# A relu and a diagonal product shared out between VectorE, ScalarE and GpSimd in one stage of a long kernel

**Trace summary.** One profiled execution on the slowest core, in us unless ns is written; L12 is line 12 of the kernel. 1 busy time (PEld: TensorE's weight loads), 2 busy tenths in 40 slices (PEclk: granted clock), 3 DMA queues, 4 the chain that ended last, 5 costly groups with the idle time before them and its releaser, 6 DMA issues. The chain is left out here.

```text
span 2417.3 us, 31211 instructions
## 1 busy us (share of the span) xinstructions
PE 2084.9 (86%) x8844; PEld 1220.9 (51%) x8844; DVE 1995.6 (83%) x5164; ACT 1763.9 (73%) x2341; POOL 1445.7 (60%) x1324
## 2 busy tenths in 40 slices
PE   6578988989888889989889898888888895799996
PEld 3234544544444444445444454444444552499982
DVE  7379999998998999999999989999994597733337
ACT  2288898888988988988988889899992542233346
POOL 3567986886877877879868868788776000000001
PEclk9779999999999999999989999999999997799996
DMA  2331221221211211212212212112112100103011
GB/s 70 130 72 38 50 57 23 59 57 25 61 43 38 62 43 40 57 38 51 57 23 60 57 25 59 42 39 52 34 23 54 30 0 6 33 1 81 1 46 35
DMA packets 221584, 107.16 MB, mean 44 GB/s; under 512 B 187733, under 2 KB 217485, under 8 KB 219978
## 3 DMA queue, kind: packets, MB, share of 16 engines
q1 hardware_dynamic: 221138, 104.52, 17.6%
q0 software_dynamic: 112, 0.53, 0.1%
q10 hardware_dynamic: 168, 0.12, 0.0%
HBM read 74.90 MB, written 30.21 MB: 43 GB/s over the span
## 5 line engine op out<-in xcount | busy, mean ns | idle before, releaser
L517 PE MATMUL n_ps_s<-s_u,s_tri 128*128 128x384 f32 (+1 forms) x2240 | 986.0, 529 | 137.8 <-DVE s_u L821 136.3
L821 DVE SCALAR_TENSOR_TENSOR s_u<-s_phi,n_bc,n_ps_s 128x192 f32<-128x192 f32 x2336 | 852.1, 405 | 88.9 <-PE n_ps_s L517 88.9
L811 DVE SCALAR_TENSOR_TENSOR s_u<-s_u,n_bc,n_ps_x 127x192 f32<-127x192 f32 x2336 | 852.8, 406 | 6.7 <-ACT s_u L605 5.4
L713 POOL TENSOR_TENSOR n_half<-s_u 127x384 f32<-127x384 f32 x584 | 582.0, 1003 | 260.2 <-DVE s_u L821 246.4
L588 ACT ACTIVATE s_phi<-n_ps_z 128x512 f32<-128x512 f32 x876 | 502.0, 586 | 71.8 <-PE n_ps_z L480 69.3
L517 PEld LDWEIGHTS n_ps_s<-s_u,s_tri 128*128 128x128 f32 (+1 forms) x2240 | 356.0, 197 | 372.7 <-issue 201.1
L600 ACT ACTIVATE s_u<-s_phi,s_eps 127x1024 f32<-127x1024 f32 x438 | 503.2, 1149 | 24.9 <-DVE s_u L811 11.1
L605 ACT ACTIVATE s_u<-s_u 127x1024 f32<-127x1024 f32 x438 | 459.7, 1050 | 4.6
L480 PE MATMUL n_ps_z<-n_ad,n_z 96*128 96x256 bf16 (+3 forms) x1848 | 357.1, 289 | 46.7 <-ACT s_phi L588 29.7
L480 PEld LDWEIGHTS n_ps_z<-n_ad,n_z 96*128 96x128 bf16 (+3 forms) x1848 | 165.8, 102 | 395.6 <-issue 152.2
L717 POOL TENSOR_TENSOR n_half<-n_half 127x384 f32<-127x384 f32 x292 | 315.5, 1081 | 22.9
(11 more groups left out here) (206 smaller groups left out, 2375.4 us busy)
## 6 DMA issues: line engine op xcount, KB each, us to landing
n_z<-zc_scratch SPq DMA_DIRECT2D x876, 47.6 KB, 2.5
zc_scratch<-n_parts SPq DMA_DIRECT2D x54, 381.0 KB, 3.2
n_xg<-xi_scratch SPq DMA_DIRECT2D x14, 762.0 KB, 4.5
s_tw<-in_tw SPq DMA_DIRECT2D x8, 648.0 KB, 4.8
xi_scratch<-s_phi SPq DMA_DIRECT2D x3, 1152.0 KB, 4.2
xi_scratch<-s_u SPq DMA_DIRECT2D x3, 1152.0 KB, 8.3
p_ti<-in_ti SPq DMA_DIRECT2D x8, 432.0 KB, 3.8
s_low<-in_x SPq DMA_DIRECT2D x2, 864.0 KB, 8.6
```

The lines of the kernel that those rows point to most:

```text
L517: nc.tensor.matmul(ps_s[0:ROWS + 1, i % 3, 0:2 * E], tri[0:n, :], xs[0:n, j % B, p * 2 * E:(p + 1) * 2 * E], start=True, stop=True).then_i ...
L713: p_.tensor_tensor(half[:, min(i, 1), :], x[:, 0:2 * E], x[:, 2 * E:4 * E], ALU.add).then_inc(halved, 1)
L811: ins = v_.scalar_tensor_tensor(by_gd(xs[0:ROWS, j % B, n * E:(n + 1) * E]), by_state(gs[0:ROWS, j % 2, :], n), scalar(j, ROWS, 0, n), by_ ...
L821: ins = v_.scalar_tensor_tensor(by_gd(xs[0:ROWS + 1, j % B, n * E:(n + 1) * E]), by_state(phi[0:ROWS + 1, j % PR, :], n), scalar(j, ROWS + ...
```

**Timings so far.**

- median of 3 runs: 2423.18 us (2420.19 to 2425.49)
- profiled execution, its own time: 2419.17 us
- its span: 2417.3 us
- busy, share of the span: PE 86%, DVE 83%, ACT 73%, POOL 60%
- mean granted TensorE clock: 0.934 of full speed
- PE and DVE in the projection (L1384, L1396): PE first starts at 2078.2 us, DVE runs from 2079.82 to 2111.12 us

**Computes.**

```python
h = jnp.einsum('bnc,hc->bnh', x, w1)
h = jax.nn.relu(_bn(h, bn1_gamma, bn1_beta, bn1_mean, bn1_var))
X = jnp.fft.fft(h, axis=1, norm='ortho')
rd = jnp.diagonal(r)
idg = jnp.diagonal(i)
xr = jax.nn.relu(X.real * rd - X.imag * idg + rb)
xi = jax.nn.relu(X.imag * rd + X.real * idg + ib)
y = jnp.fft.ifft(xr + 1j * xi, axis=1, norm='ortho').real.astype(jnp.float32)
```

**Change tried.** For banks i with i % 3 != 2 (16 of 24) the product with the imaginary diagonal leaves VectorE. VectorE still writes the real product for every bank, and both for the other 8. For the 16, ScalarE waits for VectorE's read of the bank, then writes the relu to a contiguous SBUF buffer (a ring of 4), and GpSimd multiplies it by the diagonal into `s.hi` at the stride of 48. TensorE's refill of a bank, and the bias step at the end, wait for the new semaphores too.

```diff
+        relu = sb("a_relu", [C, 4, 2, E])
+        rectified, imag_done = sem("a_rectified"), sem("a_imag_done")
         block = ctx.enter_context(nc.Block())
+        n_b = W // 2
+        by_pool = lambda i: i % 3 != 2
+        given = [sum(map(by_pool, range(i))) for i in range(n_b + 1)]
+        real_part, imag_part = (lambda i, dst=dst: dst[:, :, 2 * i:2 * i + 2].rearrange("p e w -> p w e") for dst in (s.hr, s.hi))
+        factor = lambda q: diag[:, q, :].unsqueeze(1).to_broadcast([C, 2, E])
 
         @block.tensor
         def _(pe):
@@
                 if w % 2 == 0 and i >= 8:
-                    pe.wait_ge(h_evac, 2 * (i - 7))
+                    pe.wait_ge(h_evac, 2 * (i - 7) - given[i - 7])
+                    pe.wait_ge(rectified, given[i - 7])
@@
+        @block.scalar
+        def _(act):
+            for i in filter(by_pool, range(n_b)):
+                act.wait_ge(h_evac, 2 * i - given[i] + 1)
+                if given[i] >= 4:
+                    act.wait_ge(imag_done, given[i] - 3)
+                nc.scalar.activation(relu[:, given[i] % 4], ps[:, i % 8, 0:2 * E].rearrange("p (w e) -> p w e", w=2),
+                                     ACT.Relu).then_inc(rectified, 1)
+
+        @block.gpsimd
+        def _(pool):
+            for i in filter(by_pool, range(n_b)):
+                pool.wait_ge(rectified, given[i] + 1)
+                nc.gpsimd.tensor_tensor(imag_part(i), relu[:, given[i] % 4], factor(1), ALU.mult).then_inc(imag_done, 1)
+            pool.wait_ge(imag_done, given[n_b])
+
         @block.vector
         def _(dve):
             v_ = nc.vector
-            for i in range(W // 2):
+            for i in range(n_b):
                 dve.wait_ge(h_mm, i + 1)
                 src = ps[:, i % 8, 0:2 * E].rearrange("p (w e) -> p w e", w=2)
-                for q, dst in enumerate((s.hr, s.hi)):
-                    v_.scalar_tensor_tensor(dst[:, :, 2 * i:2 * i + 2].rearrange("p e w -> p w e"), src, 0.0,
-                                            diag[:, q, :].unsqueeze(1).to_broadcast([C, 2, E]), ALU.max,
-                                            ALU.mult).then_inc(h_evac, 1)
-
-            dve.wait_ge(h_evac, W)
+                v_.scalar_tensor_tensor(real_part(i), src, 0.0, factor(0), ALU.max, ALU.mult).then_inc(h_evac, 1)
+                if not by_pool(i):
+                    v_.scalar_tensor_tensor(imag_part(i), src, 0.0, factor(1), ALU.max, ALU.mult).then_inc(h_evac, 1)
+
+            dve.wait_ge(imag_done, given[n_b])
+            dve.wait_ge(h_evac, W - given[n_b])
             for q, dst in enumerate((s.hr, s.hi)):
                 v_.scalar_tensor_tensor(dst[:, :, 0], diag[:, 2 + q, :], origin[:, 0:1], dst[:, :, 0],
                                         ALU.mult, ALU.add).then_inc(ready, 1)
```

**Outcome.** The kernel needs nearly the same time, 0.32% less.

The changed kernel took 2415.95 us, the median of 9 runs (2410.22 to 2417.84), against 2423.91 us of the kernel before, run beside it (9 runs, 2420.19 to 2427.58). The ratio is 0.9968, with a 95% interval of 0.9960 to 0.9976. By this ratio it is faster by 7.8 us, between 5.8 and 9.7, which is 0.3% of the whole.

What follows compares the result with a forecast made beforehand. VectorE was taken to bound the projection with 48 back-to-back products; -10.4 us for 16 removed, +1 for starved first banks, +1 for the end wait, +1 for GpSimd's lag gave -7.4 us: 2415.8 us, range 2411.5 to 2419.5.

Steps and rivals of the forecast that it cites:

- its direction: Whole kernel: faster by over 0.2% with chance 0.80, within 0.2% 0.15, slower 0.05.
- 16 products less on VectorE, 0.65 us each: Projection: VectorE makes 32 of its 48 back-to-back products, 20.9 us instead of 31.3 us, 10.4 us less.
- VectorE starved by the first banks: Projection's start: TensorE at half clock gives a bank per 1.3 us, VectorE wants one every 0.87 us; about 1 us lost.
- bias step waits for the last relu and product: Projection's end: the last bank given away needs a 0.57 us relu and GpSimd's product after VectorE's read; some 1 us.
- GpSimd lags: Projection: GpSimd's two products per three banks take 2.0 to 2.6 us against VectorE's 2.6; may cost another 1 us.
- VectorE was the bound and its pace the price: Projection: VectorE's 48 products run back to back for 31.3 us, 0.65 us each; what this stretch loses the span loses.
- The way to the other side: GpSimd's strided write in the projection costs 2.2 us a product, 35 us for 16, making 2428 us; slower had chance 0.05.
- The clock: Before the transforms: TensorE idles less, but their first bank runs at half clock anyway; counted nothing, at best 2 us less.

**Why the prediction was right, and which of its terms were not.**

**The cause.** The changed kernel is faster by 7.8 us by the ratio (interval 5.8 to 9.7; 2415.95 us against 2423.91) because VectorE, which alone set the length of the projection (31.3 us of work without a gap in its 34.5 us), has 32 products to make instead of 48. It is shown by putting them back: with VectorE making all 48 again, the 16 into a spare buffer, and ScalarE's and GpSimd's work left as in the changed kernel, the kernel took 2422.75 us, a ratio of 1.0001 (0.9991 to 1.0011) to the kernel before, and the projection 35.2 us against 26.3. With 8 products moved instead of 16 the projection was shorter by 4.0 us instead of 8.2, and the kernel took 2419.04 us (ratio 0.9983).

**The forecast of 2415.8 us and its direction** hold. It was a sum of four terms, and the terms fared differently:

| term | forecast, us | measured, us | read from |
|---|---|---|---|
| 16 products less on VectorE, 0.65 us each | -10.4 | -10.4 | 31.3 us / 48 before |
| VectorE starved by the first banks | +1 | +0.9, and +0.3 for lost overlap | idle 0.47 + 0.44 us |
| bias step waits for the last relu and product | +1 | +0.6 | idle 0.64 us |
| GpSimd lags | +1 | 0 | idle 0.65 us of every 2.6 |
| VectorE's pace with ScalarE and GpSimd at work | not in it | +0.3 | 0.658 against 0.648, 32 products |
| sum | -7.4 | -8.3 by these terms, -8.2 by the two traces | |

That 2415.8 met 2415.95 us within 0.2 us is partly luck. The sum was 0.8 us short of the projection's -8.2 us, and the forecast started from a median of 2423.18 us, where the kernel before took 2423.91 us when it was run beside the changed one.

**That VectorE was the bound and its pace the price: right.** The number to take was the busy time of the group over its count (31.3 us / 48 = 0.65 us), not the mean of 805 ns, since the products overlap. With 805 ns the forecast of the first term would have been -12.9 us.

**The starvation at the start: right, with its rows read loosely.** The prediction had VectorE wait for TensorE over the first four banks. TensorE begins at the half clock and delivers a bank every 1.3 us, VectorE wants the next one after 0.66 us. Two waits, of 0.47 and 0.44 us, were measured, for the second and the third bank. The rows named for TensorE's pace do not give it: 8 records in 2 us at the half clock would be 1.0 us a bank, where banks came 1.28 us apart (VectorE's products start at 2084.85, 2086.13 and 2087.41 us), and 26 records in 4 us would be 0.62 us, where banks started 0.67 us apart at the full clock. A count in a window also takes in the records cut by its ends. The forecast left out that a product which starts alone pays its whole 0.82 us instead of the pace of 0.66, twice 0.16 us.

**The wait at the end: right, but smaller.** The bias step waits for the last relu and GpSimd's product behind it, 0.64 us instead of 1. The relu took 487 ns, where 0.57 us had been taken from an activation of the same size.

**The step that missed: GpSimd's lag.** The prediction allowed GpSimd's product up to 1.3 us, scaled from an addition of 288 elements at a stride of 48 elements that takes 950 ns, and charged 1 us for it. Measured was 1011 ns, as the 1003 ns of the contiguous 384-element addition in the kernel before. In the addition that takes 950 ns one input and the output are strided; here only the output is. So the write at a stride of 192 bytes costs GpSimd nothing visible, and GpSimd's two products per three banks (1.96 us) fit in VectorE's 2.6 us with 0.65 us to spare. The Trainium skill, "GPSIMD Engine Reference", section "7. Performance pitfalls for Q7 kernels", names a cost of reading SBUF at a step of more than 8 bytes; the trace agrees so far as the strided reader is the one that is slow (3.3 ns an element against 2.6 ns), though no run here separates its read from its write.

**The way to the other side did not come.** The prediction named one way to a slower kernel: a GpSimd product of 2.2 us for its strided write, which would make the time 2428 us. The product took 1.01 us. The margin is known now: with all 24 products given away GpSimd binds at 0.965 us each, the projection is 28.7 us, and the kernel took 2417.23 us. The share of 16 of 24 is still on VectorE's side: 32 products at 0.66 us are 21 us, and 16 at 0.97 us are 16 us. By these two paces both engines would have the same work, some 19 us, with 19 or 20 products given; that is an estimate, and no run tried it.

**Contention was no term, and it is a small one.** VectorE's products start 0.648 us apart in the kernel before, with ScalarE and GpSimd idle, and 0.658 us apart in the changed kernel. With all 48 products back on VectorE and both engines at work they start 0.657 us apart. So the company costs 0.01 us a product, 0.3 us for 32. With GpSimd's work taken away and ScalarE writing the relu in its place, VectorE's pace is 0.654 us. Which engine costs what is not shown, as ScalarE's write was changed with it. The Trainium skill, "SBUF — State Buffer", section "Who interferes with whom", says that a VectorE instruction with at most one SBUF input, outside its two-port modes, does not contend with GpSimd. Each of these products reads one operand from PSUM and one from SBUF, and the trace agrees to within those 0.004 us a product: neither engine holds the other up, and GpSimd's product takes 1011 ns beside VectorE.

**The clock: rightly counted as nothing.** Once it has risen, TensorE now keeps the full clock to the end of its work in the projection, where before it fell to half by 2098 us, after it had begun to wait for freed banks (0.3 us, four times from 2093.0 to 2096.9 us). That gives nothing, since before VectorE had banks waiting for it anyway: it was idle for 2.1 us ahead of its first bank and for none after it. The first matmuls of the transforms run at half clock in both kernels: the first eviction there comes 5.3 us after the first matmul before, and 5.4 us after it now; the second comes 2.6 us after the first before, and 3.1 us now. The clock rose later there: from 4.3 to 6.3 us after that first matmul it was 0.82 before, and from 4.5 to 6.5 us after it 0.53 now. These 0.6 us are not owed to the shorter projection: with VectorE's work put back, and the projection at its old length, the two intervals are 5.4 and 3.2 us. From the first matmul of the transforms to the end of the span the five traces with new code take 305.0 to 308.6 us, the one of before 304.6 us. What of that is the run and what the code stays open. The measured times, by their ratios, follow the projection's length without it: -8.2 us of projection and -7.8 us of time for the change, -8.8 and -8.2 us without GpSimd, -5.7 and -6.3 us with all 24 products moved, -4.0 and -4.1 us with 8 moved, +0.7 and +0.2 us with VectorE's work put back.

**What to carry to other kernels.**

Price an engine's relief by the pace of its instructions (busy time over count), then list what the shared work adds at its two edges: the first items, when the producer is still slow, and the last one, whose longer path the next step waits for. How much to give away is a balance of the two engines' paces: past it the second engine's own count sets the end. When a change is worth a few us in a long kernel, compare the stage in the traces, not the spans of single executions, which here differed by up to 6.6 us ahead of the changed code alone.

**What the hardware showed that was not expected.**

- GpSimd wrote 96 x 384 fp32 at a stride of 192 bytes in 1011 ns, against 1003 ns for an addition of as many elements (127 partitions) with a contiguous output. ScalarE did not get it for free: its relu of 96 x 384 from PSUM took 487 ns into the contiguous buffer and 836 ns into the strided operand.
- VectorE's product showed means of 805, 826 and 866 ns in three kernels whose pace, from start to start, was 0.648, 0.658 and 0.654 us (before, changed, and without GpSimd). A longer mean of an overlapping instruction is not a slower engine.
